# A decoder layer: the normalising in front of the gate moves from VectorE to GpSimd for units 0 to 6

### What is the reference?

```python
def _layernorm(x, axis=-1, eps=1e-05):
    m = jnp.mean(x, axis=axis, keepdims=True)
    v = jnp.var(x, axis=axis, keepdims=True)
    return (x - m) / jnp.sqrt(v + eps)
...
def reference(x, ctx_1024, ...):
    ...
    def _L0_attn_ref(x, wq, bq, wk, bk, wv, bv, wo, bo, gamma, beta, pe):
        ...
        scores = jnp.einsum('bhqd,bhkd->bhqk', q, k) / math.sqrt(Hd)
        attn = jax.nn.softmax(scores, axis=-1)
        out = jnp.einsum('bhqk,bhkd->bhqd', attn, v)
        out = out.transpose(0, 2, 1, 3).reshape(B, S, D)
        out = out @ wo + bo
        h = out + x
        ...
        return (h - mu) * jax.lax.rsqrt(var + LN_EPS) * gamma + beta

    def _L0_xattn_ref(x, knowledge_embeddings, Wq, bq, Wk, bk, Wv, bv, Wo, bo):
        ...
        scores = jnp.einsum('bhsd,bhnd->bhsn', Q, K) / SCALE
        k = min(TOP_K, N)
        topk_scores, topk_indices = jax.lax.top_k(scores, k)
        sparse_weights = jax.nn.softmax(topk_scores, axis=-1)
        ...
        return context @ Wo.T + bo

    def _L0_ffn_ref(x, wg, w1, w3, w2):
        ...
        logits = xt @ wg
        probs = jax.nn.softmax(logits, axis=-1)
        topv, topi = jax.lax.top_k(probs, TOP_K)
        topv = topv / topv.sum(axis=-1, keepdims=True)
        comb = jnp.zeros((T, E), dtype=x.dtype).at[jnp.arange(T)[:, None], topi].set(topv)
        out = jnp.zeros_like(xt)
        for e in range(E):
            h = jax.nn.silu(xt @ w1[e]) * (xt @ w3[e])
            out = out + comb[:, e:e + 1] * (h @ w2[e])
        return out.reshape(B, S, D)
    x = _layernorm(x + _L0_attn_ref(x, ...), axis=-1)
    x = _layernorm(x + _L0_xattn_ref(x, ctx_1024, ...), axis=-1)
    x = _layernorm(x + _L0_ffn_ref(x, ...), axis=-1)
    return x
```

### Which lines change?

In the step "join_project" of units 0 to 6 GpSimd, behind its root, subtracts the mean from `hres` into `x2` and multiplies `x2` by `rstd`, both with broadcast operands, and signals `x2_done`. VectorE does nothing for "join_norm" in these units. Since GpSimd now reads `hres` last, VectorE waits ahead of its next write of `hres` for `x2_done`, as it did for `out_done` (`free_sums`). The places of all steps are as they were.

```diff
--- before.py
+++ after.py
@@ -1048,6 +1048,11 @@
                 tt(kc_p[:, 2, :], kc_r, kc_p[:, 1, :], ALU.subtract).then_inc(s["kc_low"], 1)
                 pool.wait_ge(s["ones_ok"], 1)
 
+            def normalise(dst):
+
+                link(tt(dst, hres[:, :, :], mv[:, :, 0:1].to_broadcast([P, T, P]), ALU.subtract))
+                return tt(dst, dst, rstd[:, :].unsqueeze(2).to_broadcast([P, T, P]), ALU.mult)
+
             def inverse_root(ready, result, x, i=0, those=range(T), sums=usual):
 
                 pool.wait_ge(s[ready], x.nth(i))
@@ -1114,6 +1119,10 @@
                            ALU.subtract).then_inc(s["less_max"], 1)
                     elif name == "join_project":
                         inverse_root("var3_done", "rstd3_done", x, i, tiles(x, i), join_sums(x))
+                        if not in_halves(x):
+
+                            pool.wait_ge(s["rstd3_done"], x.nth())
+                            normalise(x2[:, x.par]).then_inc(s["x2_done"], 1)
                     elif name == "gate_scale":
                         pool.wait_ge(s["comb_done"], x.nth(i))
                         if not in_halves(x):
@@ -1134,8 +1143,7 @@
                         if not in_halves(x):
 
                             pool.wait_ge(s["rstd4_done"], x.nth())
-                            link(tt(yo[:, :, :], hres[:, :, :], mv[:, :, 0:1].to_broadcast([P, T, P]), ALU.subtract))
-                            tt(yo[:, :, :], yo[:, :, :], rstd[:, :].unsqueeze(2).to_broadcast([P, T, P]), ALU.mult).then_inc(s["out_done"], 1)
+                            normalise(yo).then_inc(s["out_done"], 1)
                 done()
             run(pool, walk)
 
@@ -1178,7 +1186,12 @@
                     last = v.tensor_scalar(dst[:, t, :], src[:, t, :], mv[:, t, 0:1], rstd[:, t:t + 1], ALU.subtract, ALU.mult)
                 last.then_inc(s[finished], 1)
 
-            unread = [0]
+            unread = [None]
+
+            def free_sums():
+
+                if unread[0]:
+                    dve.wait_ge(s[unread[0][0]], unread[0][1])
 
             def walk(steps):
 
@@ -1231,7 +1244,7 @@
                                         blocks[:, here, 0:16].rearrange("p b (s d) -> p b s d", s=2),
                                         rsum[:, k, here].unsqueeze(3).to_broadcast([P, many * 8, 2, HD]), ALU.mult).then_inc(s[finished], 1)
                     elif name == "tail_project":
-                        ge(dve, "out_done", unread[0])
+                        free_sums()
                         dve.wait_ge(s["tail_projected"], x.nth())
                         v.tensor_tensor(hres[:, :, :], ring[place % RING][:, 0:U].rearrange("p (t d) -> p t d", t=T), xpb[:, x.par],
                                         ALU.add).then_inc(s["resid_done"], 1)
@@ -1290,7 +1303,9 @@
                                         x1[:, x.par, here], ALU.add).then_inc(s["jresid_done"], 1)
                         dve.wait_ge(s["jresid_done"], x.nth(i))
                         moments(join_sums(x), "var3_done", x, those)
-                    elif name == "join_norm":
+                        if not in_halves(x):
+                            unread[0] = ("x2_done", x.nth())
+                    elif name == "join_norm" and in_halves(x):
                         normalise(x2[:, x.par], "rstd3_done", "x2_done", x, i, tiles(x, i), join_sums(x))
                     elif name == "gate_logits":
                         dve.wait_ge(s["logits_done"], x.nth(i))
@@ -1320,9 +1335,9 @@
                         link(last)
                         v.tensor_tensor(comb[:, here, :], comb[:, here, :], second[:, here, :], ALU.add).then_inc(s["comb_done"], 1)
                     elif name == "ffn_out":
-                        ge(dve, "out_done", unread[0])
+                        free_sums()
                         if not in_halves(x):
-                            unread[0] = x.nth()
+                            unread[0] = ("out_done", x.nth())
                         dve.wait_ge(s["ffn_turned"], x.nth(i))
                         those = tiles(x, i)
                         here = slice(those[0], those[-1] + 1)
```

### Where does the old version spend its time?

One profiled execution on the slowest core, in us unless ns is written; L12 is line 12 of the kernel. 1 busy time (PEld: TensorE's weight loads), 2 busy tenths in 40 slices (PEclk: granted clock), 3 DMA queues, 4 the chain that ended last, 5 costly groups with the idle time before them and its releaser, 6 DMA issues.

```text
span 872.2 us, 16165 instructions
## 1 busy us (share of the span) xinstructions
PE 713.4 (82%) x4814; PEld 506.5 (58%) x4814; DVE 681.4 (78%) x3916; ACT 467.6 (54%) x925; POOL 319.4 (37%) x319
## 2 busy tenths in 40 slices
PE   3597753888798898987898888988898898799797
PEld 2142432345576476754776565755675576688796
DVE  5649599799887998789978997789978996977200
ACT  3072742286346854486356853477357856655342
POOL 6002214032424273351534263351534255354443
PEclk9577895689899999999999998999999999899999
DMA  5700646100010126000010035000010001000000
GB/s 172 146 14 10 214 159 160 41 9 2 6 31 2 31 88 138 2 14 2 2 37 8 26 112 113 2 14 1 2 37 9 2 4 34 1 7 2 7 4 4
DMA packets 24609, 36.31 MB, mean 42 GB/s; under 512 B 2703, under 2 KB 22083, under 8 KB 22339
## 3 DMA queue, kind: packets, MB, share of 16 engines
q1 hardware_dynamic: 23803, 28.98, 13.1%
q10 hardware_dynamic: 720, 6.30, 1.8%
HBM read 25.45 MB, written 9.62 MB: 40 GB/s over the span
## 4 chain that ended last, share of the span: by engine, by line
PE 39%; DVE 37%; ACT 7%; issue 7%; POOL 6%; DMA 3%; SPq 0%; POOLq 0%; ACTq 0%; DVEq 0%
PE bank L852 15%; DVE Sc L1267 14%; DVE top_next L1272 7%; DVE nmax L1209 6%; PE bank L867 5%; PE bank L704 4%; PE bank L734 3%; PE bank L720 3%; POOL hh L1131 2%; ACT pool_mem L934 2%; PE bank L788 2%; PE bank L834 1%; DVE Ec L1279 1%; PE bank L862 1%; DVE top_first_sb L1252 1%
## 5 line engine op out<-in xcount | busy, mean ns | idle before, releaser
L1131 POOL TENSOR_TENSOR hh<-xe_mem 128x512 f32<-128x512 f32 x128 | 162.3, 1270 | 287.0 <-ACT xe_mem L882 273.8
L1209 DVE TENSOR_REDUCE nmax<-bank 128x1 f32<-128x512 f32 x256 | 163.1, 682 | 57.7 <-PE bank L704 57.2
L1267 DVE MATCH_REPLACE8 Sc<-top_next,Sc 128x77 f32<-128x77 f32 x768 | 161.1, 224 | 0.0
L882 ACT ACTIVATE xe_mem<-bank 128x512 f32<-128x512 f32 x128 | 76.3, 596 | 130.1 <-PE bank L852 130.1
L852 PE MATMUL bank<-x2T,w_sb 128*128 128x256 f32 (+1 forms) x576 | 135.9, 363 | 0.8 <-DVE nmax L1209 0.8
L867 PE MATMUL bank<-hh,w_sb 128*128 128x256 f32 x448 | 118.8, 388 | 10.1 <-POOL hh L1131 10.1
L852 PE MATMUL bank<-xeT,w_sb 128*128 128x256 f32 x448 | 118.1, 387 | 2.0 <-DVE nmax L1209 2.0
L704 PE MATMUL bank<-KS,QS 96*128 96x512 bf16 x256 | 102.1, 446 | 17.6 <-DMA QS<-parts_q 12.1
L1272 DVE MAX8 top_next<-Sc 128x8 f32<-128x77 f32 x768 | 116.3, 225 | 0.0
L934 ACT ACTIVATE pool_mem<-bank 128x512 f32<-128x512 f32 x192 | 103.0, 626 | 19.6 <-PE bank L720 19.4
L1016 ACT ACTIVATE xe_mem<-bank 128x512 f32<-128x512 f32 x128 | 76.4, 597 | 64.1 <-PE bank L852 58.2
(11 more groups left out here) (152 smaller groups left out, 1007.4 us busy)
## 6 DMA issues: line engine op xcount, KB each, us to landing
w_sb<-in_w ACTq DMA_DIRECT2D x3, 2048.0 KB, 13.2
parts_k<-kq_p SPq DMA_DIRECT2D x12, 384.0 KB, 2.8
KS<-parts_k SPq DMA_DIRECT2D x24, 192.0 KB
QS<-parts_q SPq DMA_DIRECT2D x24, 192.0 KB
pool_mem<-parts_qc SPq DMA_DIRECT2D x21, 192.0 KB
parts_q<-kq_p SPq DMA_DIRECT2D x12, 128.0 KB, 1.8
parts_qc<-qc_p SPq DMA_DIRECT2D x24, 64.0 KB, 1.8
pool_mem<-in_x SPq DMA_DIRECT2D x4, 256.0 KB, 3.0
```

Source lines behind the costliest of these rows:

```text
L882: return nc.scalar.activation(out, in_, ACT.Identity, **more)
L1131: tt(hh[:, i % 2, :], sg[:, i % 2, :], h3s[:, i % 2, :], ALU.mult).then_inc(s["hidden_done"], 1)
L1209: v.tensor_reduce(nmax[:, g, j, t:t + 1], ring[place % RING][:, :], AX.X, ALU.max, negate=True).then_inc(s["maxed"], 1)
L1267: v.match_replace(tile, top, tile, TAKEN).then_inc(s["select_step"], 1)
```

### What were the times without the change?

| | |
|---|---|
| time, median of 3 runs | 871.96 us (868.29 to 873.52) |
| profiled execution: its time, its span | 873.96 us, 872.2 us |
| mean granted TensorE clock | 0.924 |
| PE busy | 713.4 us, 82% |
| DVE busy | 681.4 us, 78% |
| ACT busy | 467.6 us, 54% |
| POOL busy | 319.4 us, 37% |

### What was predicted before the run?

VectorE and TensorE were taken to hold the end in turn, TensorE soon the limit. Of about 11 us freed on VectorE 5 us were credited, less 0.5 us for late hidden products: 867.5 us, range 861 to 874 us.

### Faster or slower?

About level: a run takes 0.38% more time than it did.

| | before | after |
|---|---|---|
| time, median of 7 runs | 871.71 us (868.29 to 873.52) | 874.28 us (873.15 to 876.20) |
| ratio, 95% interval | | 1.0038 (1.0021 to 1.0054) |
| profiled execution: its time, its span | 873.96 us, 872.2 us | 873.15 us, 871.1 us |
| mean granted TensorE clock, profiled execution | 0.924 | 0.926 |
| DVE busy | 681.4 us | 676.8 us |

The kernel is slower by 0.38%, 3.3 us by the ratio. The two profiled executions are a poor pair for this: the one of before took longer than any of the seven timed ones, the one of after is the fastest of its seven, and the stretch from the first matmul to unit 0's join, where the change has hardly begun to act, took 160.1 us before and 157.0 us after.

The account below looks back on a forecast made before the run.

Parts of the forecast that it names:

- 11 us of VectorE: Joins of seven units: two operations and the root's wait leave VectorE, taken as 1.6 us each, about 11 us.
- somewhat under half of them, 5 us: Credited gain from VectorE's freed 11 us, as TensorE, already ahead, soon becomes the limit once VectorE has caught up.
- the costs of the pair: GpSimd's two added products in the join: 0.61 us each, as the same pair costs behind the output.
- the hidden products' slack: Join at 358 us: hidden product starts about 1.35 us later but has slack, its reader beginning near 364.8 us.
- The strongest way to slower: Hidden products queued behind GpSimd's pair, seven places by 1.35 us, plus later x2: about 8 us; slower by over 1% 0.10.

### Why was the prediction wrong?

- **The cause of the loss.** The forecast was 867.5 us, 4 to 5 us faster; measured was 874.28 against 871.71 us, ratio 1.0038. The work itself did not get longer: TensorE runs the same matmuls in the same order, and in stretches in which its clock stays high the time between the same two of them is that of before within 0.1 us, but for 0.5 us less at unit 0's join, 0.6 us less at unit 2's and 0.3 us more at unit 6's: 0.8 us gained. The loss comes with stretches in which TensorE's granted clock is 1.2 instead of 2.4 GHz and which fall in other places. In one trace of the kernel after three of them, at 427, 475 and 502 us, lengthen the stretches 434.0-474.9, 474.9-486.8 and 486.8-509.8 us from 40.85, 11.89 and 23.04 to 42.26, 13.27 and 25.22 us, 5.0 us in all (of them 0.55 us a longer wait for GpSimd between two of the three), less 1.4 us where before had its own low stretch (27.49 to 26.09 us); in the other trace one of 6.8 us at 343 us adds 2.8 us. For the executions without a trace only the mean clock speaks: 0.9195 over twelve of the kernel after, 0.9218 over 35 of the kernel before on the same chip.
- **Which unit brings it.** With the normalising of unit 2 alone moved the kernel was slower (1.0026, 1.0004 to 1.0048) and its one trace showed the same three low stretches, with all from 244 us to unit 2's join as before; with units 0 to 2 moved it was slower as well (1.0023); with units 0 and 1 alone it was faster (0.9972), with units 3 to 6 alone the same (0.9989, 0.9973 to 1.0004). These do not add up to 1.0038, and unit 2's move is not the whole of it: the low stretch at 343 us, in a trace of the kernel after and in that with units 0 to 2 moved, stands ahead of unit 2's join.
- **The step that failed: what 11 us of VectorE are worth.** The forecast took VectorE to be freed of 11 us and somewhat under half of them, 5 us, as gained, since TensorE would soon become the limit. Both were too large. The 11 us were 1.6 us for each of seven units, from two of them read; in the profile of before the seven pairs of operations take 6.65 us and the waits for the root ahead of them 1.46 us, 8.1 us together. Of these the kernel got back 1.1 us (0.5 us at unit 0's join, 0.6 us at unit 2's), and 0.8 us with unit 6's loss taken off. In unit 3's join VectorE spends 0.60 us on the normalising, and then takes five maxima in a row while the six-bank ring keeps TensorE supplied; without it VectorE only waits sooner for scores. The stretch around that join is 40.85 us before, after, and with no normalising on either engine. With the normalising left out altogether, unit 2's join gave 1.3 us, unit 0's 0.5 us and the other five nothing; the kernel took 868.85 us (ratio 1.0007, 0.9978 to 1.0035). The two engines are balanced to within less than one operation in the joins of units 1, 3 and 5: 0.83 us more on VectorE, when both engines did the work, cost 0.72 us in each of them, and 0.60 us less gave nothing.
- **Right: the costs of the pair and the hidden products' slack.** The two products took 0.61 us each, as the output's pair does. In unit 2's join TensorE's wait for x2 fell from 0.67 to 0.49 us, and the hidden product that starts late (357.55 us) held up nothing. Elsewhere x2 was ready over 2 us before its reader, except in unit 6 (0.7 us).
- **The strongest way to slower was the wrong one.** It had GpSimd's queue holding up hidden products in seven places, for 8 us. That cost is nil in six of the seven; in unit 6's join 0.3 us shows, and it is GpSimd's subtraction for the selection that is held up there, not a hidden product.
- **The term left out.** No term of the forecast, up or down, stood for the clock, though the page of before has low clock in the first third of the span and again later (the granted clock in tenths, 40 slices):

```profile
PEclk9577895689899999999999998999999999899999
```

The forecast gain of 4 to 5 us was of the size that three low stretches take (1.3 to 1.7 us were measured for one of 3.4 us). The miss, 874.28 against 867.5 us, is the gain that did not come and the clock together.
- **What stays open.** Whether a given idle time is followed by a low stretch is not explained here. In the kernel before and in the one with unit 2 alone moved TensorE waits 2.1 us near 409 us and 2.0 us some 20 us later, and the clock falls behind the first in one and behind the second in the other. From unit 2's join to the first of the two waits TensorE's matmuls stand at the same distances within 0.02 us, only 0.6 us sooner. The Trainium skill ("TensorE: Matmul & The Clock Gate", section "What's actually happening") says that the gate follows how busy TensorE has been lately, and that what observes it runs freely and does not restart with the kernel. The traces agree in that the same idle time, 2.00 us ahead of the same matmul, has the clock fall behind it in one kernel's trace and not in another's; by that rule a gain of 0.6 us can move an idle time to the wrong side. That the shift alone does it, in this place and in the others, was not tried: it would need a kernel in which TensorE is late by a chosen amount and nothing else differs.

### What carries over to other kernels?

Time freed on an engine is worth what its partner's waits for it amount to, stretch by stretch; here VectorE had 37% of the chain that ended last, but over the join of unit 3 TensorE took 40.85 us with and without the freed work. Where two engines are balanced behind a ring of buffers, expect an addition to cost in full and a removal to give nearly nothing. And where the gain is below 1%, compare two or more traces of each kernel between the same matmuls and with the granted clock beside them: here 0.8 us gained at full clock ended as 3.3 us lost. A total of such a comparison is safe only over stretches that begin and end at full clock well away from a slow one: 0.2 us that looked like a gain was what the slow stretch ahead had lost.

### What did the runs show of the hardware?

- A low stretch of the same length costs different amounts by place: 3.4 us at half clock lengthened a stretch by 1.3 to 1.7 us, and 6.8 us near 755 us, where TensorE waits often, by only 1.5 to 1.6 us. One of 3.4 us near 332 us cost nothing: without it TensorE stood 1.85 us for the selection a little later, where before it does not wait at all. The mean clock of a kernel's executions (0.9214 for before, 0.9195 for after, 12 each) therefore says little about the size of a loss, though its sign fitted in five of five kernels that move some or all units.
- The clock fell to half behind single idle times of TensorE of 1.85 us (at 343 us), 2.0 us (at 431 us) and 2.1 us (at 411 us), and not behind others of 2.0 and 2.1 us in the same places.
- VectorE's normalising of a tile of 128x128 took 0.34 us alone and 0.74 us beside GpSimd's pair; its subtraction of 128x16 values took 1.19 us beside a hidden product in the kernel after, against 0.17 us before, and ended with the product. It is not VectorE alone that pays: GpSimd's addition of 128x512 took 1.82 instead of 1.26 us where an operation of VectorE had begun 0.32 us ahead of it. That operation took 1.02 us there, 1.51 us where GpSimd's addition had begun first, and 0.80 us in the median of its 32 runs. The Trainium skill ("GPSIMD Engine Reference", section "Specifications") says that GpSimd shares its SBUF interfaces with VectorE and that VectorE's instructions with two SBUF inputs or in a two-port mode contend for them; the trace agrees for the subtraction, which has two inputs in SBUF. In which mode the normalising runs, no row shows.
